# The state's update takes U copied by ScalarE and key rows masked by head

### What does this kernel compute?

```python
def step(carry, ins):
    s, mem = carry
    ...
    s = s * alpha[..., None]
    pred = jnp.einsum('bhk,bhkv->bhv', kt, s)
    s = s + (beta * kt)[..., None] * (vt - pred)[:, :, None, :]
    out = jnp.einsum('bhk,bhkv->bhv', qt, s)
    return ((s, mem), out)
```

### What was edited?

`ux` and its masking are gone. ScalarE now copies `U` (64 columns) for every pair of every group into `uq`, 128 columns in the groups that give outputs, as before. The key rows are stored twice, each time with the rows of the other head set to zero, by ScalarE's scale with a column of the head mask: eight copies of 64 partitions a group where there were four. The state's product is eight matmuls of 64 columns where it was four of 128. The orders of the engines are written out as lists and name the same parts at the same steps (the ScalarE list is shown in part); many waits are written out besides.

```diff
@@ buffers
-        vbr, kdx = (sb(n, [P, 2, NP, DK]) for n in "vbr kd_rows".split())
+        vbr = sb("vbr", [P, 2, NP, DK])
+        kdx = sb("kd_rows_by_head", [P, 2, 2, NP, DK])
-        ux = sb("ux", [P, 2, DK])
@@ TensorE, state
-                        if gives(g):
-                            pe.wait_ge(q["uq_in"], opair)
-                            if t == 0:
-                                pe.wait_ge(q["qx_ready"], 2 * outs(g) + 2)
+                        if n:
+                            pe.wait_ge(q["uq_in"], n)
+                        if gives(g) and t == 0:
+                            pe.wait_ge(q["qx_ready"], 2 * outs(g) + 2)
...
                         if t == 0:
-                            pe.wait_ge(q["drow_in"], 4 * g + 4)
-                        pe.wait_ge(q["ux_ready"], n + 1)
-                        for k in SPREAD:
-                            ins = pe.matmul(ps[HALF[k // 2], DS + k % 2, 0:2 * DK], kdx[QUAD[k], par, t, :],
-                                            ux[QUAD[k]].rearrange("p m v -> p (m v)"), start=True, stop=True,
-                                            tile_position=(32 * k, 64 * (k // 2)))
+                            pe.wait_ge(q["drow_in"], 8 * g + 8)
+                        pe.wait_ge(q["uq_in"], n + 1)
+                        for j in range(2):
+                            for k in SPREAD:
+                                ins = pe.matmul(ps[HALF[k // 2], DS + k % 2, DK * j:DK * j + DK], kdx[QUAD[k], par, j, t, :],
+                                                uq[QUAD[k], par, t, 0:DK], start=True, stop=True,
+                                                tile_position=(32 * k, 64 * (k // 2)))
                         ins.then_inc(q["ds_mm"], 1)
@@ ScalarE, state
-                    if gives(g) and u % 4 == 2:
-                        act.wait_ge(q["ux_ready"], n + 1)
-                        if outs(g) >= 2 and t == 0:
+                    if u % 4 == 2:
+                        act.wait_ge(q["u_mm"], n + 1)
+                        if g >= 2:
+                            act.wait_ge(q["ds_mm"], NP * (g - 2) + t + 1)
+                        if gives(g) and outs(g) >= 2 and t == 0:
                             act.wait_ge(q["o_in"], outs(g) - 1)
-                        act.activation(uq[:, outs(g) % 2, t, :], ps[:, UQ, 0:2 * DK], ACT.Copy).then_inc(q["uq_in"], 1)
+                            act.wait_ge(q["bu_mm"], outs(g) - 1)
+                        width = 2 * DK if gives(g) else DK
+                        act.activation(uq[:, g % 2, t, 0:width], ps[:, UQ, 0:width], ACT.Copy).then_inc(q["uq_in"], 1)
@@ ScalarE, matrices
-                    elif u == 11:
-                        act.wait_ge(q["drow_mm"], g + 1)
-                        by_half(kdx[:, g % 2], q["drow_in"])
+                    elif 48 <= u < 56:
+                        j, part = divmod(u - 48, 4)
+                        if u == 48:
+                            act.wait_ge(q["drow_mm"], g + 1)
+                            if g >= 2:
+                                act.wait_ge(q["ds_mm"], NP * (g - 1))
+                        by_half(kdx[:, g % 2, j], q["drow_in"], part, s.head_mask[HALF[part // 2], j:j + 1])
@@ VectorE, state
-                    if u % 4 == 1:
-
-                        dve.wait_ge(q["u_mm"], n + 1)
-                        dve.tensor_tensor(ux[:], U.unsqueeze(1).broadcast_to([P, 2, DK]), mask, ALU.mult)\
-                           .then_inc(q["ux_ready"], 1)
-                    elif u % 4 == 3:
+                    if u % 4 == 3:
@@ ScalarE, the order of a period, in part
+                    run(state, p, 10)
+                    run(elements, p + 2, 10)
+                    run(matrices, p + 1, 48)
...
+                    run(matrices, p + 1, 55)
+                    run(elements, p + 2, 11)
+                    run(elements, p + 2, 12)
+                    run(matrices, p + 1, 13)
+                    run(state, p, 14)
...
+                    run(elements, p + 2, 21)
+                    run(state, p, 22)
...
+                    run(fronts, p + 3, 25)
+                    run(state, p, 26)
```

More of the change, by code:

```diff
@@ L491, in recurrence, with run @@
         share = lambda u, first, steps, count: range(count * (u - first) // steps, count * (u - first + 1) // steps)
[L492 to L512, removed]
+        FIRST_PERIOD, LAST_PERIOD = -6, NG + 3
+        def run(part, g, u):
+            if 0 <= g < NG:
+                part(g, u)
         GB = (REGION - FIRST) // 2
@@ L680, in _ @@
                 gate_parts()
-                periods(state, matrices, elements, idle, idle)
+                for p in range(FIRST_PERIOD, LAST_PERIOD):
+                    run(state, p, 0)
+                    run(elements, p + 2, 2)
+                    run(elements, p + 2, 3)
+                    run(state, p, 4)
+                    run(elements, p + 2, 4)
+                    run(matrices, p + 1, 5)
+                    run(matrices, p + 1, 33)
+                    run(matrices, p + 1, 6)
+                    run(matrices, p + 1, 7)
+                    run(state, p, 8)
+                    run(elements, p + 2, 9)
+                    run(state, p, 12)
+                    run(elements, p + 2, 12)
+                    run(elements, p + 2, 13)
+                    run(elements, p + 2, 15)
+                    run(state, p, 16)
+                    run(elements, p + 2, 16)
+                    run(state, p, 20)
+                    run(elements, p + 2, 22)
+                    run(elements, p + 2, 23)
+                    run(state, p, 24)
+                    run(elements, p + 2, 24)
+                    run(elements, p + 2, 25)
+                    run(elements, p + 2, 26)
+                    run(elements, p + 2, 27)
+                    run(elements, p + 2, 33)
+                    run(state, p, 28)
+                    run(elements, p + 2, 28)
             @block.tensor
@@ L991, in _ @@
                 pe.wait_ge(q["g_in"], 4)
-                periods(state, matrices, elements, fronts, output)
+                for p in range(FIRST_PERIOD, LAST_PERIOD):
+                    run(state, p, 0)
+                    run(matrices, p + 1, 0)
+                    run(output, p - 1, 0)
+                    run(matrices, p + 1, 1)
+                    run(output, p - 1, 1)
+                    run(state, p, 2)
+                    run(matrices, p + 1, 2)
+                    run(elements, p + 2, 2)
+                    run(matrices, p + 1, 3)
+                    run(state, p, 4)
+                    run(matrices, p + 1, 4)
+                    run(elements, p + 2, 4)
+                    run(matrices, p + 1, 5)
+                    run(elements, p + 2, 5)
+                    run(state, p, 6)
+                    run(matrices, p + 1, 6)
+                    run(elements, p + 2, 6)
+                    run(matrices, p + 1, 7)
+                    run(elements, p + 2, 7)
+                    run(state, p, 8)
+                    run(matrices, p + 1, 8)
+                    run(elements, p + 2, 8)
+                    run(matrices, p + 1, 9)
+                    run(elements, p + 2, 9)
+                    run(state, p, 10)
+                    run(matrices, p + 1, 10)
+                    run(elements, p + 2, 10)
+                    run(matrices, p + 1, 11)
+                    run(elements, p + 2, 11)
+                    run(state, p, 12)
+                    run(matrices, p + 1, 12)
+                    run(matrices, p + 1, 33)
+                    run(output, p - 1, 12)
+                    run(matrices, p + 1, 34)
+                    run(fronts, p + 3, 13)
+                    run(output, p - 1, 13)
+                    run(state, p, 14)
+                    run(matrices, p + 1, 14)
+                    run(fronts, p + 3, 14)
+                    run(matrices, p + 1, 15)
+                    run(output, p - 1, 15)
+                    run(state, p, 16)
+                    run(fronts, p + 3, 16)
+                    run(output, p - 1, 16)
+                    run(fronts, p + 3, 17)
+                    run(state, p, 18)
+                    run(matrices, p + 1, 18)
+                    run(output, p - 1, 18)
+                    run(matrices, p + 1, 19)
+                    run(output, p - 1, 19)
+                    run(state, p, 20)
+                    run(matrices, p + 1, 20)
+                    run(output, p - 1, 20)
+                    run(matrices, p + 1, 21)
+                    run(output, p - 1, 21)
+                    run(state, p, 22)
+                    run(matrices, p + 1, 22)
+                    run(matrices, p + 1, 23)
+                    run(fronts, p + 3, 23)
+                    run(state, p, 24)
+                    run(fronts, p + 3, 24)
+                    run(state, p, 26)
+                    run(fronts, p + 3, 26)
+                    run(fronts, p + 3, 27)
+                    run(state, p, 28)
+                    run(fronts, p + 3, 28)
```

(221 more changed lines are left out.)

191 lines of the change are left out of this document (111 added, 80 removed).

### Where does the old version spend its time?

One profiled execution on the slowest core, in us unless ns is written; L12 is line 12 of the kernel. 1 busy time (PEld: TensorE's weight loads), 2 busy tenths in 40 slices (PEclk: granted clock), 3 DMA queues, 4 the chain that ended last, 5 costly groups with the idle time before them and its releaser, 6 DMA issues. The chain is left out here.

```text
span 1719.5 us, 53922 instructions; the slowest of 8 cores (1699.0 to 1719.5 us)
## 1 busy us (share of the span) xinstructions
PE 1295.6 (75%) x22822; PEld 944.2 (55%) x22822; DVE 1274.7 (74%) x3092; ACT 877.9 (51%) x1774; POOL 689.0 (40%) x678
## 2 busy tenths in 40 slices
PE   3235777778877887888875478888878888888885
PEld 1124555556655666666642156565556565566664
DVE  5487877777778887773223599999789999998861
ACT  4234544444445555554212256666656666666552
POOL 0324555555555565566100243344334333333320
PEclk9566677776778688888656589999999999988775
DMA  1200000000000000000001300031020030120000
GB/s 48 55 1 2 3 3 3 3 3 2 3 3 3 3 4 3 4 3 4 3 21 45 92 22 26 26 90 38 26 90 26 26 91 26 33 84 26 14 26 19
DMA packets 23361, 43.15 MB, mean 25 GB/s; under 512 B 4849, under 2 KB 15537, under 8 KB 22354
## 3 DMA queue, kind: packets, MB, share of 16 engines
q1 hardware_dynamic: 23122, 39.71, 7.9%
HBM read 22.27 MB, written 0.26 MB: 13 GB/s over the span
## 5 line engine op out<-in xcount | busy, mean ns | idle before, releaser
L1707 PE MATMUL ps<-layer_wqkv,xs 128*128 128x512 f32 x392 | 201.8, 641 | 21.9 <-POOL xs L1666 12.2
L1291 DVE TENSOR_TENSOR_SCAN ps<-small_consts,ps 128x64 f32<-128x64 f32 x512 | 149.6, 292 | 22.0 <-DVE rc_resets L1239 0.5
L553 POOL TENSOR_TENSOR rc_state_decayed<-rc_state,rc_p 128x256 f32<-128x256 f32 x128 | 81.8, 639 | 135.1 <-DVE rc_state L1310 134.1
L1757 PE MATMUL ps<-kt,qt 128*64 128x64 f32 x2048 | 88.2, 251 | 57.9 <-ACT kt L1879 57.9
L1691 POOL TENSOR_TENSOR pr<-pr,rs 128x1024 f32<-128x1024 f32 x32 | 60.8, 1901 | 151.6 <-DVE rs L2033 151.6
L1272 DVE TENSOR_TENSOR ps<-rc_thresholds,ps 128x60 f32<-128x60 f32 x512 | 112.3, 219 | 11.9 <-DVE ps L1291 0.5
L1757 PEld LDWEIGHTS ps<-kt,qt 128*64 128x64 f32 x2048 | 79.7, 162 | 74.0 <-issue 74.0
L1664 POOL COPY xs<-xa 64x160 f32<-64x160 f32 x33 | 10.3, 311 | 267.0 <-PE ps L1707 197.5
L1707 PEld LDWEIGHTS ps<-layer_wqkv,xs 128*128 128x128 f32 x392 | 72.1, 202 | 81.5 <-issue 79.1
L1901 ACT ACTIVATE pt<-ps 64x512 f32<-64x512 f32 x128 | 75.7, 591 | 67.6 <-PE ps L1769 65.6
L1310 DVE TENSOR_TENSOR rc_state<-rc_state_decayed,ps 128x256 f32<-128x256 f32 x128 | 53.3, 416 | 68.9 <-PE ps L749 66.7
(11 more groups left out here) (320 smaller groups left out, 3733.8 us busy)
## 6 DMA issues: line engine op xcount, KB each, us to landing
vs<-vs SPq DMA_DIRECT2D x33, 384.0 KB, 3.5
layer_wqkv<-in_wqkv SPq DMA_DIRECT2D x6, 1536.0 KB, 9.2
vs<-vs SPq DMA_DIRECT2D x32, 128.0 KB, 3.4
layer_wo_pairs<-in_wo SPq DMA_DIRECT2D x6, 512.0 KB, 9.4
layer_w<-in_w SPq DMA_DIRECT2D x6, 341.0 KB, 8.2
layer_w<-in_w SPq DMA_DIRECT2D x6, 192.0 KB, 6.9
x_stream<-in_x SPq DMA_DIRECT2D x4, 256.0 KB, 7.2
gate_wff<-in_L_attn_Wff SPq DMA_DIRECT2D x3, 256.0 KB, 4.3
```

The costliest lines, as they stand in the source:

```text
L553: return pool.tensor_tensor(out, x, y, ALU.mult)
L1291: dve.tensor_tensor_scan(links[:, to:to + SCAN], s.ratios, links[:, link(k):link(k) + SCAN], 0.0, ALU.mult, ALU.add).then_inc(q["resets"], 1)
L1707: ins = pe.matmul(ps[:, bank0 + m, :], xs[:, j % 2, HALO:HALO + TILE], wqkv[:, l % 2, col + 512 * m:col + 512 * m + 512], start=True, stop ...
L1757: ins = pe.matmul(ps[HALF[k], S0 + f, 64 * m:64 * m + 64], qt[:, m, n, :], kt[:, m, WIN * n:WIN * n + 2 * WIN], start=True, stop=True)
```

### How long did it take before?

| | |
|---|---|
| time, median of 3 runs | 1717.41 us (1715.32 to 1718.33) |
| profiled execution, its time | 1721.26 us |
| its span, slowest core | 1719.5 us |
| other cores' spans | 1699.0 to 1711.5 us |
| VectorE's masking (`ux`), first to last start | 182.4 to 884.6 us |
| 450 to 600 us: PE, DVE, ACT, POOL busy | 120.66, 118.33, 76.31, 85.74 us of 150 |
| 450 to 600 us: granted clock | 0.77 |
| 740 to 860 us: PE, DVE, ACT, POOL busy | 101.80, 48.72, 49.07, 52.99 us of 120 |

### What was expected?

In-order queues waiting for each other along the state's chain bound the recurrence, no engine being full. Added 1.6 + 1.4 + 2, given back 3 to 3.5, net 1.5 to 2 us over 16 groups: 1743 us, range 1700 to 1772.

### Did it help?

Slower: a run takes 5.4% more time than it did.

The changed kernel took 1813.41 us (median of 4 runs, 1812.25 to 1819.23) against 1717.87 us (1715.32 to 1733.38, 4 runs): a ratio of 1.0543 with a 95% interval of 1.0477 to 1.0609. It is slower by about 95 us, three to four times what was forecast and outside the range. One run of the kernel before beside the experiments (1736.86 us) was a slow one at a lower clock; the ratios are of the undisturbed runs, so they are not exactly the quotients of the medians.

A forecast was written before the change was run, and what follows sets the result against it.

The forecast's parts named there:

- VectorE gives 3 to 3.5 us a group back: Recurrence: removed maskings (2.3 us a group of VectorE) and part of its 72.0 us idle waiting for U return 3 to 3.5.
- the added copies of key rows cost 1.56 us a group: ScalarE: four more half copies of key rows ahead of the alpha copy, all 1.56 us a group counted as added.
- U's copy stands behind what ScalarE's queue holds: Step 22: product 1.4 us later, behind exponentials; steps 2, 6, 14, 26: 0.5 to 1.5 us each, about half absorbed.
- groups with outputs suffer less, as they had the copy already: In the six groups that give outputs ScalarE's copy of U was there already, so less is added; no size given.
- TensorE comes out even: State's product: sixteen passes of 64 columns took 0.43 us, eight of 128 columns 0.45 us, so no net change.
- The way to the other side: VectorE's queue sets the pace, ScalarE's lags fall into slack: 1717 - 30 = 1687 us; chance of faster 0.22.

### Why was the prediction wrong?

The direction held, and so did the mechanism of the costs; the credit set against them did not come. The forecast was 1743 us, with a range of 1700 to 1772, and the kernel took 1813.41.

**The cause of the slower kernel** is the place of ScalarE's work in its queue on the state's path. The changed kernel put U's copy, and twice as many copies of key rows, behind or ahead of parts of other groups. With the same instructions, and three parts of ScalarE's order moved, the time fell from 1813.41 to 1744.21 us. With U's copy given back to VectorE at its old steps it fell to 1763.27 us, and with four of the eight copies of key rows left out (and with them the second head's update) to 1784.17 us. With both it was 1728.4 us, against 1715.62 us for the kernel before on that chip. A period has 32 steps, and U's copies and the state's products stand at steps 2, 6, 10 and so on to 30. In the groups without outputs the interval from one state addition to the next grew by 2.95 us at step 14 (key rows, spike counts and alpha ahead of U's copy), 1.09 at step 22 (the exponentials) and 1.72 at step 26 (the keys' copy and squares): 5.76 of the 6.75 us that a group grew by.

**Step: VectorE gives 3 to 3.5 us a group back. This is the step that failed.** Hardly any of it can be seen. The masking (36.4 us busy, 72.0 us of waiting for U) went, and the wait ahead of the state's addition rose from 68.9 to 224.0 us: the two waits together were 141 us before and are 224 now. At steps 14 and 30, where VectorE waited for the chain already (4.6 and 2.2 us idle a group), less work on it only made it wait longer. At steps 2, 6, 10, 22 and 26 VectorE was nearly full before (0.2 to 0.5 us idle in each), and there its queue did set the pace; but a masking held up the next instruction by 0.20 us and not by 284 ns, and the waits written out in the changed kernel space out four pairs of VectorE's small instructions by 0.12 to 0.14 us each (medians), 0.5 us a group. What is left shows at step 6, which became 0.2 us shorter (6.71 to 6.53 us). In the kernel with ScalarE's order changed VectorE has no work to do for U either, and at steps 22, 26 and 30 ScalarE's copy starts 0.07 us after U is complete, where the masking had started 1.50, 0.46 and 0.07 us after it (means of groups 1 to 9). Yet these steps took 4.85, 5.42 and 4.99 us against 4.79, 5.39 and 4.91 before: none is shorter. How much the added waits on VectorE cost by themselves was not tested.

**Step: the added copies of key rows cost 1.56 us a group.** The place was right, ahead of alpha's copy, for which TensorE was waiting. The size was too small, because all eight copies take their scale from a column in memory: 467 ns each where the copies with a constant scale took 374 ns (in the changed kernel the copies of this shape that kept a constant scale still took 377 and 378 ns). The run of them grew from 1.56 to 3.92 us, by 2.36 us and not 1.56. On the state's path step 14 grew by 2.95 us, and with four copies left out it fell back by 2.03. The Trainium skill, "ScalarE: Activation LUTs", section "What ACT_TABLE_LOAD costs", states that each pointer operand of an activation adds about 93 ns; the difference here is 467 - 374 = 93 ns.

**Step: U's copy stands behind what ScalarE's queue holds; about 1.4 us at step 22 and half of 0.5 to 1.5 us at each of four other steps.** The mechanism was right. Step 22 grew by 1.09 us. The forecast's own times give 1.5 us there and not 1.4 (569.67 + 0.3 - 568.46), and part of that was absorbed: the product had ended at 569.16 and the addition began at 569.94, as VectorE was still busy. Of the others, step 26 took 1.72 us, more than the estimate, while steps 2, 6, 10 and 30 together took 0.85 us (0.16 - 0.18 + 0.44 + 0.43). At step 14 U's copy can't be told apart from the key rows in this sum, but with U copied by VectorE that step became only 0.29 us shorter. U's copy by VectorE was worth 50 us of the whole, about 3.1 us for each of 16 groups, near the 3.4 that the forecast had put down for it (1.4 + 2).

**Step: groups with outputs suffer less, as they had the copy already.** Right in direction only: 5.17 us a group against 6.75. The copy had been there, but only TensorE's next pair waited for it; now the state's product of the same pair does.

**Step: TensorE comes out even.** It held. The 0.43 us for sixteen passes of 64 columns was read from the matmuls that form U, which have another shape; the changed product itself took 0.46 us where the old one took 0.45. The products' busy time was 73.2 us before and 77.7 us after, and 74.0 us in the kernel with ScalarE's order changed. With U copied by VectorE and four copies of key rows, but sixteen passes of 64 columns kept, 13 us remain (0.86%, 0.67 to 1.06). By the intervals of groups 1 to 9 the growth is 1.24 us a group. Of it 0.72 us lie at step 14 (8.10 against 7.38), where four masked copies still take 4 x 93 ns more than the unmasked ones did, 0.37 us a group or 6 us in all; 0.49 at step 10; and 0.35 at step 22, where the two spaced out pairs of VectorE's instructions account for about 0.24. The rest was not taken apart.

**The way to the other side, a faster kernel by 30 us.** Nothing of it came. Its sum was also uneven: 2.3 us a group are 37 us over 16 groups by themselves, before any idle time is added.

So the forecast missed by 70 us. The credit of 3 to 3.5 us a group, which hardly came, is 48 to 56 us of it. The costs were forecast at 5.0 us a group, 80 us in all, and the chain grew by 101 us (6.75 us a group without outputs, 5.17 with them); the faster rest of the program took 8 us off.

### What carries over to other kernels?

When an operation moves to a less busy engine, look at what stands ahead of it in that engine's queue, not at the engine's busy share: a copy of 0.2 us came up to 6 us late on an engine that is busy for half of the time, and moving three parts of the order gave 69 us back. Credit for work taken off an engine counts only if that engine is what the next step waits for; time which it spent waiting for the chain just moves to its next wait. Read step by step whether the engine is idle or full, as its average over the stretch mixes both. What an instruction is worth in a full queue is the time by which it holds up the next one, here 0.20 us for 284 ns. Where a copy also applies a mask, price the copy as it will run.

### What was not expected of the hardware?

TensorE's granted clock fell with the waits. Over about the first eight groups of the state's chain it was 0.73 before (186 to 540 us) and 0.63 after (191 to 591 us), a mixture of the two levels of 2.4 and 1.2 GHz that leans further to the lower one. It was 0.74 again with ScalarE's order changed (187 to 539 us) and 0.74 with U's copy on VectorE (191 to 541 us), though both keep the passes of the changed kernel. The views of these two stretches, engine by engine (columns: stretch, length, then busy time and instructions of PE, PEld, DVE, ACT and POOL, granted clock, share of DMA, GB/s), after and with ScalarE's order changed:

```profile
191.00:591.00 400.00, 290.28 (x7514) 231.40 (x7511) 257.28 (x969) 186.53 (x512) 189.84 (x199) 0.63 0.01 3
```

```profile
187.00:539.00 352.00, 277.24 (x7692) 221.18 (x7692) 269.83 (x997) 192.91 (x521) 191.05 (x200) 0.74 0.01 3
```

The slower clock came with the idle time: TensorE was busy for 73% of the stretch after and for 79% with the order changed. By these rows TensorE needed 38.6 ns for a matmul record after and 36.0 ns with the order changed (290.28 / 7514 and 277.24 / 7692), so the waits seem to cost a little twice. How much of the 95 us that is was not isolated.
